# A graph network of four stages: byte addresses worked out once, more columns fetched by the queues, and ACT's rows between the steps of the edge network

## The chip, the core and the metric

The kernel runs on one core of a Trainium2 chip. The metric is the device time of one execution in microseconds, less is better. Of the core's engines the text speaks of TensorE (PE), VectorE (DVE), ScalarE (ACT), GpSimd (POOL) and SyncE (SP). An engine can also issue DMAs from its instruction stream; the profile shows what ACT and SP issue as ACTq and SPq.

## What is computed

The graph has 12,500 nodes of 64 features and 212,500 edges, ordered by their target. Four graph layers follow one another, each with a residual and a layer norm. Every layer fetches for each edge the row of its source node, weighs it, and sums over the edges of each target:

```python
# 1: degrees of src and dst, then a weighted sum
w = inv_sqrt_out[edge_src] * inv_sqrt_in[edge_dst]
h_out = segment_sum(h[edge_src] * w[:, None], edge_dst)
# 2: attention with a softmax over the edges of a target
attn = leaky_relu(a_src[src] + a_dst[dst] + edge_attr @ W_edge)
out = segment_sum(h[src] * softmax(attn), dst)
# 3: a plain sum
agg = segment_sum(x[src], dst)
# 4: keys and values from both nodes and a network over 64 edge scalars
h = silu(silu(edge_scalars @ W_fc1 + b_fc1) @ W_fc2 + b_fc2); w = h @ W_fc3 + b_fc3
kv2 = ((msg_src[edge_src] + msg_dst[edge_dst]) * edge_attr * w) @ W_kv + b_kv
attn = segment_sum(v * softmax(q[edge_dst] . k), edge_dst)
```

## The kernel before

The edges lie on 128 partitions, 1664 to a partition. They are worked in 26 chunks (CHUNKS) of 64 columns (STEP); a column is 128 edges, one of each partition, so it needs 128 rows of the node table. Sums over equal targets are running scans along the columns on DVE; a short carry phase (L747) then joins the partitions, and a phase over the nodes ends each stage.

**Fetching.** POOL fetches a column by one indirect DMA: `gather_ring` (L298) in stages one and three, `gather_chunk` (L655) in stages two and four. SP, and in stages one to three ACT, fetch the last column or the last two of a chunk in another way, `near_column` (L268): it loads the 128 node numbers into registers, 32 at a time (L272), and issues one DMA for each row (L275), whose address is worked out by a register instruction ahead of it, since the register holds a row number and not a byte offset. DVE waits for all columns of a chunk before it scans it.

**Stage one** (`first_phase`, L347) has a ring of six buffers (RING). Chunks 0 to 4 (RAW) are fetched from the input x before the degrees are known, by POOL alone; DVE counts degrees by one-hot products with PE meanwhile, then SP writes the scaled table and waits for it, and only then fetches columns, one for each chunk 5 to 24. Its loop (`store_ring`, L332) stores a scanned chunk and fetches the column of the chunk four further on; its two buffers of numbers are filled by load_near (L388). ACT fetches a column from chunk 10 on, and fills scratch memory with zeros (L614). The last chunk has no such columns and is added column by column (`add_columns`, L327).

**Stage two** (`attention_phase`, L1099) has two buffers, and one column by SP and one by ACT for each chunk. ACT also takes the exponentials (L1231, L1233).

**Stage three** (`sum_phase`, L660) has a ring of four (RING3). Beside it runs the edge network of stage four, `network_extra` (L1329): ACT takes activations in three layers (L1362, L1368, L1375), eight steps of 512 for a chunk, and stores the weights. Only when all 26 chunks of it are done does ACT fetch columns, for chunks 9 to 24. SP fetches one column of each chunk 0 to 24.

**Stage four** (`transformer_phase`, L1593) has two buffers. PE turns the rows together with the query rows (L1844, L1847), which frees the buffer for POOL; DVE multiplies (L1744), PE forms keys and values (L1859), DVE scans. SP, in this order for each chunk: the numbers of the chunk two further on (L1633, L1634), its weights (L1637), its column (L272, L275), then the store of the running sums (L1665). ACT waits for that store before it writes into the same buffer (L1810).

Stages two and four, the network and the scans over a head (`softmax_scans`, L1086) run in hardware loops over pairs of chunks, with the last pair apart.

Of the kernel before, what the change touches and what calls it, by code (L numbers as in the profile page):

```python
# [23 lines left out]
U32 = mybir.dt.uint32  # L24
ALU = mybir.AluOpType
# [3 lines left out]
P = 128  # L29
# [4 lines left out]
STEP = 64  # L34
# [23 lines left out]
NEAR, NEAR3 = 10, 9  # L58
LOADS = 32
# [114 lines left out]
class FirstTiles:  # L174

    def __init__(self, m):
# [5 lines left out]
        self.near = m.sb("near", [1, 4, P], U32)  # L182
# [85 lines left out]
def near_column(eng, kind, nc, number, out, table, sem):  # L268


    for q in range(0, P, LOADS):
        _, at = nc.values_load_multi_w_load_instructions(number[:, q:q + LOADS], engines=[kind], min_val=0,  # L272
                                                         max_val=NPAD - 1, skip_runtime_bounds_check_because=IN_RANGE)
        for k in range(LOADS):
            eng.dma_start(out[q + k:q + k + 1, :], table[ds(at[k], 1), :]).then_inc(sem, 16)  # L275


def sp_column(sp, nc, number, out, table, sem):
    near_column(sp, mybir.EngineType.SP, nc, number, out, table, sem)


def act_column(act, nc, number, out, table, sem):
    near_column(act, mybir.EngineType.Activation, nc, number, out, table, sem)


def columns_before(ch, ring, first, last):


    return sum(first <= n < last for n in range(ch % ring, ch + 1, ring))
# [57 lines left out]
def first_phase(nc, io, g, dram):  # L347
    with ExitStack() as stack:
# [17 lines left out]
        s_near = [m.sem(f"near_in{n}") for n in range(4)]  # L366
        s_by_sp, s_by_act = [m.sem(f"by_sp{k}") for k in range(RING)], [m.sem(f"by_act{k}") for k in range(RING)]
# [4 lines left out]
        def _(sp):  # L372
            sp.dma_start(t.src[:, :], io["src"][:, 0:COLS]).then_inc(s_src, 16)
            sp.dma_start(x[:, :, :], node_view(io["x"])).then_inc(s_x, 16)

            sp.wait_ge(s_counts, 1)
# [9 lines left out]
            def load_near(n):  # L386
                if n < CHUNKS - 1:
                    sp.dma_start(t.near[:, n % 2, :], io["near"][:, n * P:(n + 1) * P]).then_inc(s_near[n % 2], 16)  # L388

            for n in (RAW, RAW + 1):  # L390
                load_near(n)
            sp.wait_ge(s_store, 16 * PARTS)

            def fetch(ch):

                n = ch + RING - 2
                if RAW <= n < CHUNKS - 1:
                    k = n % RING
                    sp.wait_ge(s_near[n % 2], 16 * ((n - RAW) // 2 + 1))
                    if n >= RING:  # L400
                        sp.wait_ge(s_out[k], 16 * (n // RING))
                        sp.wait_ge(s_scan, n - RING + 2)
                    sp_column(sp, nc, t.near[:, n % 2, :], rows[:, k, STEP - 1, :], dram["table0"], s_by_sp[k])
                    load_near(n + 2)
# [4 lines left out]
        def _(pool):  # L409
# [11 lines left out]
            for ch in range(CHUNKS):  # L421
# [8 lines left out]
                cols = STEP - (RAW <= ch < CHUNKS - 1) - (NEAR <= ch < CHUNKS - 1)  # L430
                gather_ring(pool, ch, RING, rows, io["x"] if ch < RAW else dram["table0"], t.src, cols, s_rows, s_tail)

        @block.vector
        def _(dve):
# [16 lines left out]
            nc.vector.tensor_scalar(hist["minus_lo"][:, :], hist["lo"][:, :], -1.0, 0.5, ALU.mult, ALU.add).then_inc(s_low, 1)  # L451
            dve.wait_ge(s_turn, 1)
# [82 lines left out]
            for ch in range(CHUNKS - 1):  # L535
# [16 lines left out]
                by_sp, by_act = columns_before(ch, RING, RAW, CHUNKS - 1), columns_before(ch, RING, NEAR, CHUNKS - 1)  # L552
                dve.wait_ge(s_rows[k], 16 * (STEP * (ch // RING + 1) - by_sp - by_act))
                if ch >= RAW:
                    dve.wait_ge(s_by_sp[k], 16 * P * by_sp)
                if ch >= NEAR:
                    dve.wait_ge(s_by_act[k], 16 * P * by_act)
# [6 lines left out]
        def _(act):  # L564
# [15 lines left out]
            def load_near(n):  # L580
                if n < CHUNKS - 1:
                    act.dma_start(t.near[:, 2 + n % 2, :], io["near"][:, (CHUNKS + n) * P:(CHUNKS + n + 1) * P]
                                  ).then_inc(s_near[2 + n % 2], 16)

            for n in (NEAR, NEAR + 1):
# [1459 lines left out]
```

## Time and profile before

| | us |
|---|---|
| median of 3 runs | 9265.57 (9264.4 to 9266.26) |
| the profiled execution, its own time | 9267.57 |
| its span | 9265.8 |
| POOL busy | 6804.5 (73%) |
| DVE busy | 4906.0 (53%) |
| PE busy | 2695.0 (29%) |
| ACT busy | 937.6 (10%) |

Busy time counts only work of an engine itself: the instructions that load registers and issue DMAs are not in it, so SP has no share at all and ACT's queue work is not in its 10%. For these the timeline of the queue is read. Idle time put down to "issue" is time in which an engine waited for nothing that the profile shows. The stages end by the timeline at about 2073, 4400, 6560 and 8998 us, with carry and node phases behind each.

### The profile page before, as it was taken

The page shows a single profiled execution, that of the slowest core. Times are in us where ns is not written, and L with a number is a line of the kernel's source. Part 1 is how long each engine was busy: PE and PEld are TensorE (multiplying, and loading weights), DVE is VectorE, ACT ScalarE, POOL GpSimd, SP SyncE. Part 2 cuts the span into 40 slices and gives each one's busy share as a digit, 9 for nine tenths or more (in the row PEclk, how much of TensorE's full clock was granted, in tenths as well). Part 3 has the DMA queues.
Part 4 walks back from the last instruction along what each step waited for, and adds up shares of the span by engine and source line. Part 5 has one row for each costly group of instructions (what it writes and reads, how often), then busy time and mean ns, then how long its engine had stood idle before and what let it go on. Part 6 is the DMA issues. An engine that isn't in the chain of part 4 may idle for free. (4 is left out here: it accounts for less than half of the span.)

```text
span 9265.8 us, 124035 instructions
## 1 busy us (share of the span) xinstructions
PE 2695.0 (29%) x14951; PEld 1890.7 (20%) x14951; DVE 4906.0 (53%) x13853; ACT 937.6 (10%) x1712; POOL 6804.5 (73%) x7109
## 2 busy tenths in 40 slices
PE   5533221001000000000199400000135666666661
PEld 4422111001000000000033100000023444444441
DVE  9999664222233333333512222222258999899984
ACT  5300000000000000000277300000010000000000
POOL 7777777777777777776677777777757777777764
PEclk9999999996555555555599755555567777777775
DMA  1244333351232222222356422222234444434431
GB/s 47 68 137 135 111 111 111 118 176 59 50 80 71 71 68 71 68 70 60 110 209 228 145 64 55 64 55 55 59 92 151 142 142 140 136 130 138 134 111 55
DMA packets 406783, 948.87 MB, mean 102 GB/s; under 512 B 182998, under 2 KB 203671, under 8 KB 378676
## 3 DMA queue, kind: packets, MB, share of 16 engines
q0 software_dynamic: 227200, 240.97, 13.6%
q1 hardware_dynamic: 91160, 357.93, 10.3%
q10 hardware_dynamic: 87710, 343.96, 9.9%
q14 instruction: 692, 5.67, 0.2%
q8 instruction: 21, 0.34, 0.0%
HBM read 503.61 MB, written 438.68 MB: 102 GB/s over the span
## 5 line engine op out<-in xcount | busy, mean ns | idle before, releaser
L655 POOL DMA_INDIRECT edges_rows<-table,edges_idx x3250 | 3076.1, 946 | 994.8 <-issue 994.5
L298 POOL DMA_INDIRECT edges_rows<-x,edges_src x1623 | 1531.4, 944 | 521.8 <-issue 494.9
L298 POOL DMA_INDIRECT first_rows<-table,first_src x1309 | 1256.0, 959 | 400.9 <-issue 399.0
L311 DVE TENSOR_TENSOR_SCAN edges_rows<-edges_keep,edges_rows 128x64 f32<-128x64 f32 x1600 | 386.2, 329 | 1578.8 <-DMA edges_rows<-x,edges_src 1578.8
L742 DVE TENSOR_TENSOR_SCAN edges_at<-edges_factors,edges_at 128x64 f32<-128x64 f32 x3432 | 845.3, 332 | 0.0
L311 DVE TENSOR_TENSOR_SCAN first_rows<-first_flags,first_rows 128x64 f32<-128x64 f32 x1600 | 385.8, 327 | 594.0 <-issue 546.4
L1194 DVE TENSOR_TENSOR edges_delta<-edges_rows,edges_at 128x256 f32<-128x256 f32 x26 | 11.1, 427 | 1241.2 <-DMA edges_rows<-table,edges_idx 1241.2
L1255 PE MATMUL edges_score<-edges_w_edge,edges_attr 128*128 128x32 f32 x416 | 93.9, 402 | 1930.9 <-DMA edges_attr<-in_e 1930.9
L157 PE MATMUL first_count<-first_oh_lo,first_oh_hi 128*98 128x128 bf16 x3328 | 404.2, 315 | 809.9 <-DVE first_oh_lo L131 809.9
L857 PE MATMUL carry_ps<-g_ident,carry_both 128*68 128x128 f32 (+1 forms) x10 | 3.0, 421 | 2042.9 <-DVE carry_rpk L803 2042.9
L1844 PE MATMUL edges_turned<-g_ident,edges_rows 128*128 128x128 f32 x1664 | 483.9, 380 | 311.5 <-DMA edges_rows<-table,edges_idx 221.2
L1859 PE MATMUL edges_keys<-edges_w_kv,edges_weight 128*128 128x128 f32 x1664 | 405.3, 332 | 485.6 <-DVE edges_weight L1744 484.1
L157 PEld LDWEIGHTS first_count<-first_oh_lo,first_oh_hi 128*98 128x98 bf16 x3328 | 360.3, 202 | 853.8 <-DVE first_oh_lo L131 853.8
L1255 PEld LDWEIGHTS edges_score<-edges_w_edge,edges_attr 128*128 128x128 f32 x416 | 90.6, 330 | 1934.2 <-issue 1934.2
L742 DVE TENSOR_TENSOR_SCAN edges_run<-edges_falls,edges_run,edges_rows 128x64 f32 x1664 | 438.1, 336 | 32.7 <-issue 16.3
L1847 PE MATMUL edges_turned<-g_ident,edges_at 128*64 128x128 f32 x3328 | 441.0, 351 | 0.0
L742 DVE TENSOR_TENSOR_SCAN edges_run<-edges_factors,edges_run 128x64 f32<-128x64 f32 x1728 | 428.8, 330 | 0.0
L857 PEld LDWEIGHTS carry_ps<-g_ident,carry_both 128*68 128x68 f32 (+1 forms) x10 | 1.1, 152 | 2044.2 <-DVE carry_rpk L803 2044.1
L1859 PEld LDWEIGHTS edges_keys<-edges_w_kv,edges_weight 128*128 128x128 f32 x1664 | 308.2, 231 | 530.9 <-DVE edges_weight L1744 498.7
L1844 PEld LDWEIGHTS edges_turned<-g_ident,edges_rows 128*128 128x128 f32 x1664 | 310.0, 233 | 474.7 <-issue 392.4
L131 DVE TENSOR_TENSOR first_oh_lo<-first_iota,first_flags 128x1408 bf16<-128x1408 bf16 (+1 forms) x208 | 405.1, 1948 | 0.0
L298 POOL DMA_INDIRECT first_rows<-in_x,first_src x320 | 309.1, 966 | 100.9 <-issue 97.2
(299 smaller groups left out, 6051.9 us busy)
## 6 DMA issues: line engine op xcount, KB each, us to landing
run_softmax<-edges_run SPq DMA_DIRECT2D x52, 2304.0 KB
at_dst<-first_zeros ACTq DMA_DIRECT2D x26, 4224.0 KB
edges_at<-at_dst ACTq DMA_DIRECT2D x26, 4224.0 KB
edges_rows<-table SPq DMA_DIRECT2D x3328, 0.3 KB
edges_rows<-table ACTq DMA_DIRECT2D x3328, 0.3 KB
edges_attr<-in_e ACTq DMA_DIRECT2D x26, 2048.0 KB
weight<-edges_weight ACTq DMA_DIRECT2D x26, 2048.0 KB
edges_weight<-weight SPq DMA_DIRECT2D x26, 2048.0 KB
```

What stands on the lines that cost most here:

```text
L131: nc.vector.tensor_tensor(hist["oh_lo"][:, s, 0:own, :], hist["iota"][:, :].unsqueeze(1).to_broadcast([P, own, P]), bc(lo, P), ALU.is_equa ...
L157: last = nc.tensor.matmul(hist["count"][0:HI, c0:c0 + P], hist["oh_hi"][:, s, u, :], hist["oh_lo"][:, s, u, :], start=False, stop=False, s ...
L298: pool.indirect_dma_start(out=rows[:, k, u, :], out_offset=None, in_=table, in_offset=bass.IndirectOffsetOnAxis(ap=src[:, ch * STEP + u:ch ...
L311: last = nc.vector.tensor_tensor_scan(out=line, data0=keep, data1=line, initial=rows[:, (ch - 1) % ring, STEP - 1, f:f + 1] if ch else 0.0 ...
L655: pool.indirect_dma_start(out=rows[:, slot, u, 0:width], out_offset=None, in_=table, in_offset=bass.IndirectOffsetOnAxis(ap=idx[:, slot, u ...
L742: return nc.vector.tensor_tensor_scan(out=flat[:, ds(f + rw, STEP, rw)], data0=keep, data1=dflat[:, ds(df, STEP, dw)], initial=flat[:, ds( ...
L857: last = nc.tensor.transpose(ps[0:sums, n * P:(n + 1) * P], both[:, plane, :], g["ident"][:, :])
L1194: step(nc.vector.tensor_tensor(fall, rows[:, h, :, FEAT:FEAT + HEADS], at[:, h, 1:STEP + 1, :], ALU.add))
L1255: last = nc.tensor.matmul(score[:, h, k * 8 * HEADS:(k + 1) * 8 * HEADS], attr[:, h, k, :], w_edge[:, :], start=True, stop=True)
L1844: nc.tensor.matmul(out, rows[:, h, j:j + 2, :].rearrange("p a f -> p (a f)"), g["ident"][:, :], start=True, stop=False, skip_group_check=True)
L1847: last = nc.tensor.matmul(out[a * FEAT:(a + 1) * FEAT, :], at[:, h, 1 + j + a, FEAT:2 * FEAT], g["ident"][:, :], start=False, stop=a == 1, ...
L1859: last = nc.tensor.matmul(bank[:, i % 2, k * P:(k + 1) * P], weight[:, h, 4 * i + k, :], w_kv[:, part * P:(part + 1) * P], start=True, sto ...
```

## The change

1. DVE multiplies the node numbers once, at the start, by the bytes of a row (a shift by 8, and a product with 4 x 72 for the wider table of stage two); SP stores both lists in memory. `near_rows` takes a byte view of the table, so that a register holds the offset itself.
2. Columns are dealt out by three functions. SP takes a second column in every chunk with ch % 4 == 3 in all stages, and in stage one also the column of chunks 0 to 3 and two of chunk 4, from the input x and before it waits for the counts. ACT takes a second one where ch % 6 == 5 in stages one and two, one for each chunk 0 to 24 in stage three, and none in stage four, as before. POOL's columns become 1615, 1602, 1608 and 1632, from 1629, 1612, 1623 and 1638.
3. In stage three ACT fetches 16 rows of a column after each of the eight steps of the network.
4. All hardware loops are written out.

```diff
-def near_column(eng, kind, nc, number, out, table, sem):
-    for q in range(0, P, LOADS):
-        _, at = nc.values_load_multi_w_load_instructions(number[:, q:q + LOADS], engines=[kind], min_val=0,
-                                                         max_val=NPAD - 1, skip_runtime_bounds_check_because=IN_RANGE)
-        for k in range(LOADS):
-            eng.dma_start(out[q + k:q + k + 1, :], table[ds(at[k], 1), :]).then_inc(sem, 16)
+def by_sp(stage, ch):
+    if ch == CHUNKS - 1 and stage in (1, 3):
+        return 0
+    if stage == 1 and ch < RAW:
+        return 1 + (ch == RAW - 1)
+    return 1 + (ch % 4 == 3)
+
+def by_act(stage, ch):
+    if ch == CHUNKS - 1 and stage in (1, 3) or stage == 1 and ch < NEAR or stage == 4:
+        return 0
+    return 1 + (ch % 6 == 5 and stage < 3)
+
+def by_pool(stage, ch):
+    return STEP - by_sp(stage, ch) - by_act(stage, ch)
+
+def near_rows(eng, kind, nc, number, out, table, sem, first, count):
+    width = out.shape[1]
+    flat = table.rearrange("n f -> (n f)").bitcast(U8)
+    rows = out.bitcast(U8)
+    _, at = nc.values_load_multi_w_load_instructions(number[:, first:first + count], engines=[kind], min_val=0,
+                                                     max_val=(NPAD - 1) * 4 * width, skip_runtime_bounds_check_because=IN_RANGE)
+    for k in range(count):
+        eng.dma_start(rows[first + k:first + k + 1, :], flat[ds(at[k], 4 * width)].unsqueeze(0)).then_inc(sem, 16)
...
# stage one, SP
+            sp.dma_start(t.offset[:, 1, :], io["near"]).then_inc(s_number, 16)
+            sp.wait_ge(s_offset, 2)
+            for n, name in enumerate(("offset_sum", "offset_softmax")):
+                sp.dma_start(dram[name].rearrange("(n p) -> n p", p=P), t.offset[:, n, :]).then_inc(s_offsets, 16)
...
+            for n in range(RAW):
+                fetch_near(n)
             sp.wait_ge(s_counts, 1)
...
# stage one, DVE
+            dve.wait_ge(s_number, 16)
+            nc.vector.tensor_single_scalar(t.offset[:, 0, :], t.offset[:, 1, :], 8, ALU.logical_shift_left).then_inc(s_offset, 1)
+            dve.wait_ge(s_offset, 1)
+            nc.vector.tensor_scalar(t.offset[:, 1, :], t.offset[:, 1, :], float(4 * ATT), None, ALU.mult).then_inc(s_offset, 1)
...
# stage three, ACT
-            work["act"](act)
             act.wait_ge(s_near, 16)
-            for n in range(NEAR3, CHUNKS - 1):
-
-                act.wait_ge(s_out[n % RING3], 16 * (n // RING3))
-                act.wait_ge(s_scan, n - RING3 + 2)
-                act_column(act, nc, near[:, (CHUNKS + n) * P:(CHUNKS + n + 1) * P], rows[:, n % RING3, STEP - 2, :], table,
-                           s_by_act[n % RING3])
+
+            def start(n):
+                if n < CHUNKS - 1 and n >= RING3:
+                    act.wait_ge(s_out[n % RING3], 16 * (n // RING3))
+                    act.wait_ge(s_scan, n - RING3 + 2)
+
+            def fetch(n, piece):
+                if n < CHUNKS - 1:
+                    act_rows(act, nc, near[:, number_row(n, by_sp(3, n)):number_row(n, by_sp(3, n) + 1)],
+                             rows[:, n % RING3, STEP - by_sp(3, n) - 1, :], table, s_by_act[n % RING3], piece * PIECE, PIECE)
+
+            work["act"](act, start, fetch)
...
# network_extra, ACT, in each step q of a chunk
+                if q < SUBS:
+                    fetch(ch, q)
...
# stage four, SP
                     sp.wait_ge(s_number[h], 16 * (c + 2))
-                    sp.sem_inc(s_pass, 1)
-                    sp_column(sp, nc, near[:, h, :], rows[:, h, STEP - 1, :], dram["table3"], s_by_sp[h])
+                    fetch(ch + 2, h)
```

The rows below are the instruction order of one engine: line, operation, output<-inputs, shape, and xN where N equal ones follow each other. Before, on SP, the start of its columns in stage one: the last work on the table, the numbers of two chunks (L388), the stores of two chunks (L337), then the first column, whose rows are pairs of a register instruction (ISA) and a DMA.

```order
L384 DMA table<-first_x 128x896 x7
L388 DMA first_near<-in_near 1x128 x2
L337 DMA run_sum<-first_rows 128x4096 x2
L272 TENSOR_LOAD first_near
L275 ISA
L275 DMA first_rows<-table 1x64
```

Now, on SP, from its first instruction: the numbers, the two lists of offsets, and the first column of chunk 0 from in_x.

```order
L413 DMA first_src<-in_src 128x1664
L414 DMA first_x<-in_x 128x6272
L416 DMA first_offset<-in_near 104x128
L419 DMA offset_sum<-first_offset 104x128
L419 DMA offset_softmax<-first_offset 104x128
L424 DMA first_near<-offset_sum 1x256 x2
L311 TENSOR_LOAD first_near
L314 DMA first_rows<-in_x 1x256 x32
```

SP's first columns moved ahead of the counts, and the register instruction between the DMAs is gone.

Before, on ACT in stage three, the beginning of the network's first chunk (edges_pre is what PE made): activations follow each other.

```order
L1362 ACTIVATE edges_hid<-edges_pre,edges_bias 128x512
L1366 REGISTER_ALU
L1368 ACTIVATE edges_hid<-edges_pre,edges_bias 128x512
L1362 ACTIVATE edges_hid<-edges_pre,edges_bias 128x512
L1366 REGISTER_ALU
L1368 ACTIVATE edges_hid<-edges_pre,edges_bias 128x512
L1373 ISA
L1375 ACTIVATE edges_weight<-edges_pre,edges_bias 128x512
```

Now, on ACT at the same place (L1429, L1435, L1442 are the three layers).

```order
L1429 ACTIVATE edges_hid<-edges_pre,edges_bias 128x512
L1435 ACTIVATE edges_hid<-edges_pre,edges_bias 128x512
L311 TENSOR_LOAD edges_near
L314 DMA edges_rows<-x 1x256 x16
L1429 ACTIVATE edges_hid<-edges_pre,edges_bias 128x512
L1435 ACTIVATE edges_hid<-edges_pre,edges_bias 128x512
L1442 ACTIVATE edges_weight<-edges_pre,edges_bias 128x512
L311 TENSOR_LOAD edges_near
```

A load of 16 offsets and 16 row DMAs came between the third layer of one step and the first layer of the next.

Before, on SP in stage four, after the loop's branch: numbers, weights, then the column; the store follows the column.

```order
L1079 UNCONDITIONAL_BRANCH
L1079 ISA
L1633 ISA
L1633 DMA edges_idx<-in_src 128x64
L1634 ISA
L1634 DMA edges_near<-in_near 1x128
L1657 ISA
L1637 ISA
L1637 DMA edges_weight<-weight 128x4096
L1660 ISA
L272 TENSOR_LOAD edges_near
```

Now, on SP at the corresponding place, the end of a chunk with one column and the head of the next.

```order
L314 DMA edges_rows<-table 1x256 x32
L1740 DMA run_softmax<-edges_run 128x4608
L1703 DMA edges_idx<-in_src 128x64
L1704 DMA edges_near<-offset_sum 1x384
L1708 DMA edges_weight<-weight 128x4096
L311 TENSOR_LOAD edges_near
L314 DMA edges_rows<-table 1x256 x32
```

The branch and the register instructions are gone; the pair L311 and L314 stands four times in a chunk of one column and eight times in a chunk of two, ahead of the store L1740.

## Rows read from the trace of the kernel before

**Rows 1.** The page: busy time of the engines, and the costliest group.
```profile
PE 2695.0 (29%) x14951; PEld 1890.7 (20%) x14951; DVE 4906.0 (53%) x13853; ACT 937.6 (10%) x1712; POOL 6804.5 (73%) x7109
...
L655 POOL DMA_INDIRECT edges_rows<-table,edges_idx x3250 | 3076.1, 946 | 994.8 <-issue 994.5
```
**Rows 2.** Windows in stages one to four, POOL: length, busy us (instructions), PEclk, DMA, GB/s.
```profile
829.00:1988.00 1159.00, 875.83 (x929) 1.00 0.38 120
2350.00:4367.00 2017.00, 1525.76 (x1610) 0.50 0.28 69
4592.00:6536.00 1944.00, 1469.05 (x1557) 0.65 0.35 109
7029.00:8997.00 1968.00, 1488.09 (x1575) 0.73 0.41 136
```
**Rows 3.** Windows, the same columns, DVE in stage four.
```profile
7029.00:8997.00 1968.00, 1804.51 (x5857) 0.73 0.41 136
```
**Rows 4.** Timeline of POOL: start, us, what [idle before <-releaser].
```profile
499.69 0.94 POOL L298 DMA_INDIRECT first_rows<-table,first_src  x1 [1.84 <-DVE first_rows L311]
```
**Rows 5.** Instructions of L275 and L272 on SP: count, ns min/median/max, first and last start.
```profile
L275 SPq FUSED_REGOPS  x12416: 37/37/46, 505.3 to 8960.6; - x198
...
L275 SPq MOVE first_rows<-table x2560: 29/29/29, 505.4 to 2011.9; - x197
L275 SPq DMA_DIRECT2D first_rows<-table x2560: 224/225/1202, 505.5 to 2012.0; - x197
...
L272 SPq TENSOR_LOAD <-first_near x80: 2054/2146/7501, 499.3 to 1996.7; - x80
```
**Rows 6.** Timeline of SP's queue, stage one.
```profile
361.77 0.39 SPq L377 DMA_DIRECT2D count_src<-first_counts  x1
...
1261.76 66.57 SPq L275 DMA_DIRECT2D first_rows<-table  x128
...
1335.91 66.53 SPq L275 DMA_DIRECT2D first_rows<-table  x128
...
1944.65 67.53 SPq L275 DMA_DIRECT2D first_rows<-table  x128
```
**Rows 7.** Timeline of DVE, stage one: its start, last scan and last additions.
```profile
11.28 0.88 DVE L455 CAST first_turned<-first_spread 64x512 bf16<-64x512 f32 x2 [0.83 <-PE first_spread L622]
...
2013.31 15.58 DVE L311 TENSOR_TENSOR_SCAN first_rows<-first_flags,first_rows 128x64 f32<-128x64 f32 x64 [58.52 <-issue]
...
2028.92 10.51 DVE L327 SCALAR_TENSOR_TENSOR first_rows<-first_rows,g_keep 128x64 f32<-128x64 f32 x32
...
2070.11 2.53 DVE L327 SCALAR_TENSOR_TENSOR first_rows<-first_rows,g_keep 128x64 f32<-128x64 f32 x8 [7.48 <-DMA first_rows<-table,first_src]
```
**Rows 8.** Timelines of SP's queue, ACT's queue and DVE, stage two.
```profile
3009.74 60.18 SPq L275 DMA_DIRECT2D edges_rows<-table  x128
...
3056.89 62.01 ACTq L275 DMA_DIRECT2D edges_rows<-table  x128
...
4369.75 0.42 DVE L1194 TENSOR_TENSOR edges_delta<-edges_rows,edges_at 128x256 f32<-128x256 f32 x1 [47.42 <-DMA edges_rows<-table,edges_idx]
```
**Rows 9.** Window of the edge network in stage three, ACT, columns as in rows 2.
```profile
4591.00:5215.00 624.00, 441.37 (x636) 0.96 0.63 222
```
**Rows 10.** Timelines of SP's queue and ACT, then waits (us, times, longest), stage four.
```profile
7797.85 60.03 SPq L275 DMA_DIRECT2D edges_rows<-table  x128
7858.08 0.39 SPq L1665 DMA_DIRECT2D run_softmax<-edges_run  x1
7866.19 0.37 SPq L1633 DMA_DIRECT2D edges_idx<-in_src  x1
...
7953.20 1.28 ACT L1810 ACT_TABLE_LOAD   x1 [20.98 <-DMA run_softmax<-edges_run]
...
ACT edges_run L1810 <- DMA run_softmax<-edges_run: 251.2, 13, 20.6
...
DVE edges_run L1734 <- issue: 73.9, 11, 7.7
```

More of the change, by code:

```diff
@@ new lines, in by_sp, with so_far @@
+def by_sp(stage, ch):
[10 more added lines that the diff above has]
+    return STEP - by_sp(stage, ch) - by_act(stage, ch)
+def so_far(by, stage, ch, ring):
+    return sum(by(stage, n) for n in range(ch % ring, ch + 1, ring))
@@ L286, in columns_before @@
-def columns_before(ch, ring, first, last):
-    return sum(first <= n < last for n in range(ch % ring, ch + 1, ring))
+    for first in range(0, P, LOADS):
+        act_rows(act, nc, number, out, table, sem, first, LOADS)
 def gather_ring(pool, ch, ring, rows, table, src, cols, s_rows, s_tail):
@@ L689, in fetch @@
                         sp.wait_ge(s_scan, n - RING3 + 2)
-                    sp_column(sp, nc, near[:, n * P:(n + 1) * P], rows[:, k, STEP - 1, :], table, s_by_sp[k])
+                    for i in range(by_sp(3, n)):
+                        sp_column(sp, nc, near[:, number_row(n, i):number_row(n, i + 1)], rows[:, k, STEP - 1 - i, :], table, s_by_sp[k])
             for ch in range(1 - RING3, 0):
@@ L1216, in chunk @@
                 softmax_scans(dve, nc, run[:, h, :, :], falls[:, :, :], grow, rows[:, h, :, :], s_scan)
-            with dve.Fori(0, CHUNKS // 2) as c:
-                for h in range(2):
-                    chunk(c, h)
+            for ch in range(CHUNKS):
+                chunk(ch // 2, ch % 2)
         @block.scalar
@@ L1225, in _, with fetch @@
             act.wait_ge(s_near, 16)
-            act_column(act, nc, near[:, CHUNKS * P:(CHUNKS + 1) * P], rows[:, 0, STEP - 2, :], dram["table1"], s_by_act[0])
+            def fetch(ch, h):
+                for i in range(by_act(2, ch)):
+                    k = by_sp(2, ch) + i
+                    act_column(act, nc, near[:, number_row(ch, k):number_row(ch, k + 1)], rows[:, h, STEP - 1 - k, :], dram["table1"],
+                               s_by_act[h])
+            fetch(0, 0)
             def chunk(c, h, last):
@@ L1240, in chunk @@
                     act.sem_inc(s_pass, 1)
-                    act_column(act, nc, near[:, ds((CHUNKS + 1 + ch) * P, P)], rows[:, 1 - h, STEP - 2, :], dram["table1"],
-                               s_by_act[1 - h])
-            every_chunk(act, chunk)
+                    fetch(ch + 1, 1 - h)
+            every_chunk(chunk)
         @block.tensor
@@ L1341, in network_extra, with act @@
     s_act = [m.sem(f"act{i}") for i in range(3)]
-    def act(act):
+    def act(act, start, fetch):
         for i in range(3):
@@ L1381, in chunk @@
                 act.dma_start(attr[:, h, :, :], io["e64"][:, ds((ch + 2) * CP, CP), :]).then_inc(s_attr[h], 16)
-        every_chunk(act, chunk)
+        for ch in range(CHUNKS):
+            chunk(ch // 2, ch % 2, ch >= CHUNKS - 2)
         for h in range(2):
@@ L1645, in _, with fetch @@
                 load_weight(h, h)
+            def fetch(ch, h):
+                for i in range(by_sp(4, ch)):
+                    sp_column(sp, nc, near[:, h, i, :], rows[:, h, STEP - 1 - i, :], dram["table3"], s_by_sp[h])
             for h in range(2):
                 sp.wait_ge(s_number[h], 16)
-                sp_column(sp, nc, near[:, h, :], rows[:, h, STEP - 1, :], dram["table3"], s_by_sp[h])
+                fetch(h, h)
             def chunk(c, h, last):
```

239 lines of the change are left out of this document (125 added, 114 removed).

## The prediction, before the changed kernel ran

> **What bounds the kernel now.** I began with the page's shares: GpSimd (POOL) is busy 6804.5 of 9265.8 us, more than any other engine, and the idle time ahead of its gathers is put down to "issue", 994.5 of 994.8 us for the two softmax stages [rows 1]. Then the windows: in the long stretches of the four stages POOL issues 929, 1610, 1557 and 1575 gathers in 1159, 2017, 1944 and 1968 us, which is 1.248, 1.253, 1.249 and 1.250 us each [rows 2]. It is the same pace everywhere, so POOL waits for nothing there, and a column taken from it is worth 1.25 us **as long as no other engine becomes later**. VectorE (DVE) has room in stages one to three; in stage four it works 1804.5 of 1968 us [rows 3]. The one wait of POOL for a buffer in its rings is 1.84 us at 499.69, for the scan of chunk 1 [rows 4].
>
> The engine that matters next is SP, which fetches one column of each chunk row by row. In stage one a column repeats every 1335.91 - 1261.76 = 74.15 us [rows 6], against POOL's 62 x 1.248 = 77.4 us for the rest of a chunk: SP is nearly as full as POOL. It needs no buffer to come free: the scans of the last chunks begin when SP's column lands (SP's last row ends at 2012.2, the scan of chunk 24 begins at 2013.31 after 58.52 idle, [rows 6, 7]). POOL still ends the stage: the last additions wait for its gather and end at 2072.6 [rows 7].
>
> **The price of a row.** Before, a row by SP is FUSED_REGOPS 37, MOVE 29 and DMA 225 ns [rows 5]. In stage two, where nothing holds it, 128 rows and the three loads between them take 60.18 us [rows 8]; less 3 x 2.15 [rows 5] that is 0.42 a row, so some 40 ns lie between instructions. The new kernel loads byte offsets, so FUSED_REGOPS goes with its gap: 37 + 40 = 77 ns less, 0.335 a row. The MOVE isn't in the instruction order of either kernel; it comes with every such DMA, so I keep it (if it goes too, 69 ns more). In stage one the same span is 66.57 us [rows 6], 6.4 more: some ten rows wait about 0.95 us each for the queue while the zero fills run. Those get no faster, so an SP column saves 118 x 0.077 = 9.1 us there and 9.9 elsewhere. A second column in a chunk costs 4 loads of 2.15 and 128 x 0.335 = 51.5, say 52 us.
>
> **Stage one.** POOL loses 14 columns. Six are of chunks 0 to 4, whose end is given by DVE and the counts, not by POOL: at 499.69 POOL waits for a scan anyway [rows 4], so they bring nothing. The other eight bring 8 x 1.25 = 10. SP's six early columns (6 x 52 = 312 us) begin near 20 us and end before the counts at 361.8 [rows 6], so they are hidden. DVE's wait for the numbers, ahead of its histogram (first such step at 11.28, [rows 7]), holds all behind it by 0 to 5 us, since they queue behind the load of x; I take 3. SP from chunk 5 on: 20 columns each 9.1 faster, -182; five second columns (chunks 7, 11, 15, 19, 23), +260; its end moves from 2012.2 to 2012.2 + 3 + 260 - 182 = 2093. Then the scan of chunk 24 (15.6 us) and 64 additions of 0.328 us [rows 7], 21 us, which can't start before it: 2093 + 1 + 15.6 + 21 = 2131, against 2072.6. **Stage one: +58 us.** The bound passes from POOL to SP. The step hangs on the row: 10 ns either way on some 3,200 rows move it by 32 us. Bounds: -7 (SP keeps up: -10 + 3), which needs the column by about 2028, a row of 0.313; and +95, if the extra column costs the 60 us of an old one.
>
> **Stage two.** 10 columns less, -12.5. ACT's second column at chunks 5, 11, 17 and 23 makes its round about 106 instead of 56 us (62.01 before, [rows 8]). DVE waited 47.42 us for gathers at 4369.75 [rows 8], which absorbs most of that; by ACT's surplus of 21 us in each normal round it is late by some 37, 23 and 9 us in the following chunks, while POOL is still gathering the next buffer. At the end about 10 us of lateness remain from chunk 23. Loops written out save about 1.5 at the last scans. **-4 us** (-14 to +8).
>
> **Stage three.** 15 columns less, -18.7. ACT's column now sits between the network's steps. The network alone ran 26 chunks in 624 us with ACT busy 441 [rows 9], 24 us each. The column adds 8 loads of 16 registers (half of 2.15, with a gap 1.4) and 128 rows of 0.325: 11 + 42 us. Wholly in a row that is 77 us, POOL's pace exactly; but the activations run on the engine while its queue goes on issuing, so 60 to 75. TensorE and the weights it makes are needed only in stage four, so they have time. I take **-19 us** (-19 to +300, see the rivals).
>
> **Stage four.** 6 columns less, -7.5. SP's store of the running sums is issued only after the column (7797.85 to 7858.08, [rows 10]), and ACT waits for that store (20.98 us at 7953.20, 251.2 in 13 cases, [rows 10]). A second column delays the store by 52 us every fourth chunk; as single ones get 10 us shorter, ACT and with it DVE come some 18 us late there. PE's turning of the rows frees POOL's buffer, and lies 40 us ahead, so POOL does not stall; of the tail 0 to 8 us remain. The jump of a loop cost SP 7866.19 - 7858.47 = 7.7 us [rows 10] and DVE 73.9 us in 11 places [rows 10]; that goes and covers part of it. **-2 us** (-20 to +25).
>
> On this last row a rule bears. The Trainium skill, "Runtime: NRT & Kernel Launch", section "Instruction fetch mechanics", says that a taken branch breaks the sequential prefetch, so that kernels prefer full unrolling. The trace agrees: 7.7 us of SP at the loop's end. By that rule alone stage four would gain what the branches cost, up to 73.9 us, were DVE its bound; the windows show POOL as the bound there, so the rule moves slack only. The same page (same section) says that a TENSOR_LOAD into registers costs some 200 ns a register; 32 would be 6.4 us. By it the five extra columns of stage one would cost 17 us more each, +85. The row says 2.1 us for 32 [rows 5], 66 ns each, and the measurement decides.
>
> **Sum**: 58 - 4 - 19 - 2 = +33 us on the profiled run's 9267.57 us (span 9265.8 and 1.8 around it): 9301. That run is 2 us above the median of 9265.57, on which I put it: **9299 us**.
>
> **The rivals.** A: SP keeps up in stage one. It needs a row of 0.313 us or less; with the MOVE gone as well a row is 0.266. Then POOL bounds all stages: -7, -14 (the shorter double column of ACT leaves no tail), -19 and -5, together -45 or a little less: 9225. For it: SP's gaps are 40 ns by subtraction only, and 22 ns suffice. Against it: MOVE stands with each of the 2560 rows as each DMA does [rows 5]. 0.32.
> M: between the two, a row of 0.316 to 0.328: stage one +5 to +45, near 9265. 0.16.
> B: my forecast, on the slower side: SP becomes the bound of stage one because its extra columns (260 us) outweigh what its rows save (182). From a row of 0.323 us on the whole is slower than before. 9299, its own range 9275 to 9350. 0.44.
> C: ACT in stage three does not hold POOL's pace. If its queue waits at rows as SP's did in stage one (6 us a column) and activations and rows alternate strictly, its round is 77 + 6 = 83 to 91 us against 77: 25 x 6 to 14 us more, +150 to +350 in place of -19: 9450 to 9650. It decides from a round of 77 us on. For it: 24 + 11 + 42 reaches that without any stall. Against it: ACT's 441 of these 624 us are engine time beside which the queue may issue. 0.08.
>
> **The chances.** 0.2% (18.5 us) is about what a measurement of this kernel can tell from no change. Faster: A, 0.32. Within: M, 0.16. Slower: B and C, 0.52. Eight in ten: from A's lower end, 9215, to B with the stage-four bound and a dearer extra column, 9299 + 27 + 37 and some more, 9390; C and the edges of A lie outside. The two signs are nearly even, so B's own range, 9275 to 9350, stands beside it.
>
> **What would show it.** In the profile after: SP's FUSED_REGOPS at the rows gone, MOVE there or not, and a row's distance (0.335 or not); SP's cycle in stage one, 65 single and 117 double; the end of the last SP row of stage one near 2093 (2028 or less is A), with DVE's last scan just behind it and POOL finished 50 us earlier. In stage three POOL's gathers at 1.25 us without waits (C: waits for s_scan or the stores, DVE waiting for ACT's rows). In stages two and four POOL at 1.25 us and the carry as far behind the last gather as before. I am wrong above all if the stalls of SP's rows in stage one change with its pace, since I took them as fixed.

## The result, and the profile after

The changed kernel takes 9317.14 us (median of 5 runs, 9315.66 to 9318.37) against 9265.57: a ratio of 1.0056, 95% interval 1.0041 to 1.0071. It is slower, by 52 us; 9299 was forecast. The sign and nearly the size came out, but not by the way that was forecast, as the stages show. The page of the kernel after (busy time; then the costliest group):

```profile
PE 3132.5 (34%) x14951; PEld 2021.8 (22%) x14951; DVE 4883.7 (52%) x13855; ACT 859.7 (9%) x1678; POOL 6754.1 (73%) x7064
...
L714 POOL DMA_INDIRECT edges_rows<-table,edges_idx x3234 | 3056.1, 945 | 1084.0 <-issue 984.1
```

Against [rows 1] POOL has 45 instructions fewer and 50.4 us less to do, yet its idle time ahead of L714 grew from 994.8 to 1084.0 us, and the growth is not "issue". Its waits over the whole kernel name it (engine, line, what it waited for: us, times, longest):

```profile
POOL edges_rows L714 <- DMA edges_idx<-in_src: 99.3, 7, 30.6
```

These are the node numbers of POOL's own gathers, which SP's queue loads. There was no such wait before. POOL's gathers in windows of the four stages, columns as in [rows 2]:

```profile
829.00:1988.00 1159.00, 875.78 (x929) 1.00 0.45 124
2345.00:4427.00 2082.00, 1510.55 (x1598) 0.50 0.30 66
4664.00:6590.00 1926.00, 1455.07 (x1544) 0.69 0.41 111
7040.00:8990.00 1950.00, 1473.83 (x1562) 0.71 0.42 135
```

Stages one, three and four run at 1.247 to 1.248 us a gather (1.248 to 1.250 by [rows 2]); in stage two it is 1.303, from 1.253. Cut at POOL's first gather of a stage and its first instruction of the carry phase behind it, the time divides so:

| us | before | after | difference | forecast |
|---|---|---|---|---|
| stage one, from the start | 2076.7 | 2068.6 | -8.1 | +58 |
| stage two | 2059.1 | 2138.6 | +79.5 | -4 |
| stage three | 2034.1 | 2015.5 | -18.6 | -19 |
| stage four | 2104.2 | 2095.8 | -8.4 | -2 |
| carry and node phases | 991.7 | 996.9 | +5.2 | 0 |

In the last line, 7.3 us are added ahead of stage four, where POOL's first gather waits 12.9 us for its numbers; before, it stood 2.1 us there.

SP's queue in stage one, in the last four rounds (to set beside [rows 6]; a row of x256 is a double column), and then the last scan and the last additions on DVE ([rows 7]):

```profile
1741.28 50.91 SPq L314 DMA_DIRECT2D first_rows<-table  x128
...
1798.56 103.16 SPq L314 DMA_DIRECT2D first_rows<-table  x256
...
1907.80 55.44 SPq L314 DMA_DIRECT2D first_rows<-table  x128
```
```profile
1988.24 15.58 DVE L350 TENSOR_TENSOR_SCAN first_rows<-first_flags,first_rows 128x64 f32<-128x64 f32 x64 [58.53 <-DMA first_rows<-table,first_src]
...
2061.98 2.53 DVE L366 SCALAR_TENSOR_TENSOR first_rows<-first_rows,g_keep 128x64 f32<-128x64 f32 x8 [7.43 <-DMA first_rows<-table,first_src]
```

SP's last row ends at 1963.24, not at 2093. The last scan no longer waits for SP but for POOL's gathers ("first_src" in the releaser), so POOL bounds stage one.

In stage two, this is the path to the longest wait. ACT's queue, DVE, SP's queue and POOL in order of time:

```profile
2734.73 106.91 ACTq L314 DMA_DIRECT2D edges_rows<-table  x256
```
```profile
2842.84 0.42 DVE L1255 TENSOR_TENSOR edges_delta<-edges_rows,edges_at 128x256 f32<-128x256 f32 x1 [86.63 <-DMA edges_rows<-table]
```
```profile
2869.58 0.36 SPq L1203 DMA_DIRECT2D run_softmax<-edges_run  x1
2869.99 0.45 SPq L1205 DMA_DIRECT2D edges_idx<-in_src  x1
...
2877.86 100.62 SPq L314 DMA_DIRECT2D edges_rows<-table  x256
2978.53 0.36 SPq L1203 DMA_DIRECT2D run_softmax<-edges_run  x1
2978.94 0.42 SPq L1205 DMA_DIRECT2D edges_idx<-in_src  x1
```
```profile
2986.92 0.94 POOL L714 DMA_INDIRECT edges_rows<-table,edges_idx  x1 [30.58 <-DMA edges_idx<-in_src]
```

ACT fetches two columns of chunk 5. DVE's first step on that chunk waits 86.63 us for them instead of the usual 48 ([rows 8]), and so its scan ends late. SP waits for that scan; then it stores chunk 5, loads the numbers of chunk 7 and fetches the two columns of chunk 7 in one go, 100.62 us. Only behind these stand the numbers of chunk 8, and POOL, which was done with chunk 7 at 2956.3, stands still until they land. The same 30.6 us come back at 3957.4 (chunks 17, 19 and 20); three more waits in between and behind are of 6.8, 9.3 and 8.1 us.

### The profile page after: what moved, and what is told of

Read it like the earlier page. It is cut to its first block and busy times, and to the rows that moved or that the text cites. A ratio compares the mean times of both kernels' runs of the same rounds, so it can differ in the third digit from the quotient of the medians.

```text
span 9315.4 us, 108980 instructions
## 1 busy us (share of the span) xinstructions
PE 3132.5 (34%) x14951; PEld 2021.8 (22%) x14951; DVE 4883.7 (52%) x13855; ACT 859.7 (9%) x1678; POOL 6754.1 (73%) x7064
## 5 line engine op out<-in xcount | busy, mean ns | idle before, releaser
L714 POOL DMA_INDIRECT edges_rows<-table,edges_idx x3234 | 3056.1, 945 | 1084.0 <-issue 984.1
L337 POOL DMA_INDIRECT edges_rows<-x,edges_src x1608 | 1517.2, 944 | 517.1 <-issue 490.4
L337 POOL DMA_INDIRECT first_rows<-table,first_src x1301 | 1248.1, 959 | 408.5 <-issue 396.7
L1919 PE MATMUL edges_turned<-g_ident,edges_rows 128*128 128x128 f32 x1664 | 511.1, 399 | 418.8 <-DMA edges_rows<-table,edges_idx 418.8
L1475 PE MATMUL edges_pre<-edges_hid,edges_fc 128*128 128x512 f32 x416 | 361.4, 965 | 775.0 <-ACT edges_hid L1429 774.9
L1922 PE MATMUL edges_turned<-g_ident,edges_at 128*64 128x128 f32 x3328 | 462.4, 366 | 0.0
L804 DVE TENSOR_TENSOR_SCAN edges_run<-edges_falls,edges_run,edges_rows 128x64 f32<-128x64 f32 x1664 | 411.7, 327 | 3.8
L1481 PE MATMUL edges_pre<-edges_hid,edges_fc 128*128 128x512 f32 x416 | 364.4, 977 | 91.9 <-ACT edges_hid L1435 91.9
L1934 PE MATMUL edges_values<-edges_w_kv,edges_weight 128*128 128x128 f32 x1664 | 383.9, 319 | 0.0
```

Of the source, the lines that this page charges most:

```text
L337: pool.indirect_dma_start(out=rows[:, k, u, :], out_offset=None, in_=table, in_offset=bass.IndirectOffsetOnAxis(ap=src[:, ch * STEP + u:ch ...
L714: pool.indirect_dma_start(out=rows[:, slot, u, 0:width], out_offset=None, in_=table, in_offset=bass.IndirectOffsetOnAxis(ap=idx[:, slot, u ...
L804: return nc.vector.tensor_tensor_scan(out=flat[:, ds(f + rw, STEP, rw)], data0=keep, data1=dflat[:, ds(df, STEP, dw)], initial=flat[:, ds( ...
L1475: nc.tensor.matmul(pre[1][:, r % 2, :], w[1][:, :], hid[0][:, r % 2, :], start=True, stop=True).then_inc(s_mm[1], 1)
L1481: nc.tensor.matmul(pre[2][:, r % 2, :], w[2][:, :], hid[1][:, r % 2, :], start=True, stop=True).then_inc(s_mm[2], 1)
L1919: nc.tensor.matmul(out, rows[:, h, j:j + 2, :].rearrange("p a f -> p (a f)"), g["ident"][:, :], start=True, stop=False, skip_group_check=True)
```

## Experiments

The edits are of the changed kernel, unless another is named; `...` marks what is left out, wait conditions and index limits that go with the lines shown. Stage times are cut as in the table above. A kernel marked "one run" was timed once; the others are medians of 4 to 10 runs.

**ACT's second columns in stage two taken away.**

```diff
-    return 1 + (ch % 6 == 5 and stage < 3)
+    return 1 + (ch % 6 == 5 and stage == 1)
```

> The changed kernel, but in stage two ACT takes one column of each chunk (POOL 4 more). Theory: the +80 us of stage two come where ACT's second column (chunk n = 5, 17) delays the scan of n, and SP, released by that scan, starts its own second column of chunk n + 2 (7, 19), behind which the numbers of chunk n + 3 stand; POOL's five waits for these numbers, 85 us, vanish, and the tail of 50 shrinks to 40. Stage two from 2139 to about 2059 - 7 = 2048 to 2052 us, the whole from 9317 to 9225 to 9232. Rival: SP's second column alone (100.6 us and more than a chunk of POOL, 77) starves POOL of numbers; then its waits stay, 30 us at each second column, and the whole stays above 9280.

Measured: 9228.26 us, ratio to the kernel before 0.996 (0.9946 to 0.9975). POOL's waits in stage two:

```profile
POOL carry_row L846 <- SPq L815: 36.9, 1, 36.9
...
POOL edges_rows L714 <- DMA edges_idx<-in_src: 0.9, 1, 0.9
```

In the changed kernel these were 50.2 and 86.4. Stage two is 2338.8 to 4386.0, 2047.2 us, and the theory had 2048 to 2052. SP's second columns are all there (102.20 us at 2839.55), so they alone starve nobody.

**SP's second columns in stage two taken away, ACT's kept.**

```diff
-    return 1 + (ch % 4 == 3)
+    return 1 + (ch % 4 == 3 and stage != 2)
```

> The changed kernel, but in stage two SP takes one column of each chunk (POOL 6 more); ACT's second ones stay. Theory (the two second columns together make the wait): POOL's waits for numbers vanish or are below 10 us in all, tail 45 to 50, stage two 2139 - 85 + 7 = 2061 us, the whole near 9240. Rival (ACT's second column alone is at fault): the waits of 30 us at chunks 8 and 20 stay, the whole near 9320.

Measured: 9233.74 us (one run). The wait for numbers is 1.0 us, with ACT's 106 us columns in place; the wait ahead of the carry stays at 49.3 us, as in the changed kernel, and is 36.9 without ACT's second columns. Stage two takes 2061.5 us, 2.4 more than before: that is close to the case that the prediction had worked out. Neither second column alone makes POOL wait for numbers; both together cost it 85 us.

**ACT's second columns two chunks away from SP's.**

```diff
-    return 1 + (ch % 6 == 5 and stage < 3)
+    return 1 + (ch % 6 == (5 if stage == 1 else 4) and stage < 3)
```

> The changed kernel with ACT's second columns of stage two at chunks 4, 10, 16 and 22 in place of 5, 11, 17 and 23, so that none stands two chunks ahead of one of SP's (3, 7, 11, ...), nor in the same one. Theory (a wait arises only where the two second columns follow each other by two chunks or coincide): POOL's waits for numbers, 85 us, vanish with all 4 columns still taken from it; stage two 2139 - 85 - 5 = 2048 us with a tail of 37 to 45, the whole 9223 to 9231. Rival (any second column of ACT costs POOL its wait once SP has second ones too): 20 us or more of waits stay, the whole above 9245.

Measured: 9282.79 us, 1.0019 (1.001 to 1.0029). The theory in its narrow form falls:

```profile
POOL edges_rows L714 <- DMA edges_idx<-in_src: 58.2, 6, 21.3
POOL carry_row L846 <- SPq L815: 39.0, 1, 39.0
```

The longest waits are shorter (20 and 21 in place of 31 us) and stand at the same chunks, 8 and 20. After ACT's column of chunk 4 SP issues its stores at 2791.76 and 2857.96, 66 us apart where POOL's pace is 77: it makes good 11 us in a round, and runs straight into its second column at 2866.32 still late. So it isn't the distance of two chunks that counts. What fits both kernels is how late SP is when its long round begins.

**SP's second column one round later.** The changed kernel issues the store, the numbers and both columns of chunk n + 2 in one round; here the second one waits until the store and the numbers of the next round are out.

```diff
-                    fetch(ch + 2, h)
+                    fetch(ch + 1, 1 - h, 1)
+                    fetch(ch + 2, h, 0)
...
```

> The changed kernel, all its columns kept; in stage two SP's second column of a chunk is issued one round later, behind the store, the numbers and the edge attributes of the next chunk and ahead of that chunk's first column. Theory (POOL waits only because the numbers stand behind two columns, 100.6 us, on SP): POOL's waits for numbers fall from 85 us to 10 or less and stage two from 2139 to about 2055, the whole to 9230 to 9240. Rival (the chain passes through DVE: what arrives late is the chunk's data, and the numbers only follow the scan): the second column now comes still later for its own chunk, DVE waits for SP's rows, POOL's waits turn from numbers to scans of the same size or more, the whole above 9290.

Measured: 9292.93 us, 1.003 (1.0018 to 1.0041). POOL's waits for numbers in stage two are 62.5 us. They are neither gone nor changed into waits for scans:

```profile
2938.74 0.36 SPq L1203 DMA_DIRECT2D run_softmax<-edges_run  x1
2939.15 0.43 SPq L1205 DMA_DIRECT2D edges_idx<-in_src  x1
...
2947.10 100.31 SPq L314 DMA_DIRECT2D edges_rows<-table  x256
3047.46 0.36 SPq L1203 DMA_DIRECT2D run_softmax<-edges_run  x1
3047.87 0.51 SPq L1205 DMA_DIRECT2D edges_idx<-in_src  x1
```

The edit was badly chosen: the second column of one chunk now stands beside the first of the next, and between two loads of numbers there are again 256 rows. The wait comes a round later (21.0 us at 3056.1) instead of 30.6 at 2986.9. It took away 24 us and tells nothing for either theory beyond that.

**The same with ACT's single columns**, the edit of s2_act_single on top:

```diff
-    return 1 + (ch % 6 == 5 and stage < 3)
+    return 1 + (ch % 6 == 5 and stage == 1)
```

> As s2_split, with ACT's single columns in stage two as in s2_act_single (9228 us, no waits of POOL for numbers). Theory: there is nothing left for the split to bring, 9224 to 9232. Rival as for s2_split: the later second column costs even without ACT's, above 9240.

Measured: 9225.2 us, 0.9958 (0.9942 to 0.9975), the same as without the split.

**More second columns by SP in stage two, ACT's single.**

```diff
-    return 1 + (ch % 4 == 3)
+    return 1 + (ch % 3 == 2 if stage == 2 else ch % 4 == 3)
```

> As s2_act_single (ACT's single columns in stage two, 9228 us, POOL never waits there for numbers), but in stage two SP takes a second column in every third chunk (2, 5, ..., 23: 8 in place of 6; POOL 2 fewer). SP's rounds are 58 and 111 us: three chunks 227 against POOL's 3 x 77 = 231, so SP catches up before the next. Theory (only a late start of SP's double round makes POOL wait): no waits for numbers, -2.5 us, 9223 to 9229. Rival (the margin of 4 us in three chunks is eaten by waits for the scans): waits of 5 to 20 us at some chunks, 9240 to 9330.

Measured: 9215.62 us, 0.9947 (0.993 to 0.9964), the fastest of all. Stage two takes 2044.4 us, 2.7 less than with six second columns, which is two columns of POOL (2.5), and no waits: SP's double round by itself is hidden even in every third chunk. Of the whole difference to 9228.26 another 9 us lie at the start of stage four, where POOL's first gather waited 3.9 in place of 12.8 us for its numbers. With the change's columns in stage four this wait is 12.7 to 12.9 us in some kernels and 3.7 to 3.9 in others, without a pattern that I can name, so the last 9 us are not shown to come from the edit.

**The columns dealt out as before**, with byte offsets, written-out loops and ACT's rows between the network's steps.

```diff
     if stage == 1 and ch < RAW:
-        return 1 + (ch == RAW - 1)
-    return 1 + (ch % 4 == 3)
+        return 0
+    return 1
...
-    if ch == CHUNKS - 1 and stage in (1, 3) or stage == 1 and ch < NEAR or stage == 4:
+    if ch == CHUNKS - 1 and stage in (1, 3) or stage == 1 and ch < NEAR or stage == 3 and ch < 9 or stage == 4:
         return 0
-    return 1 + (ch % 6 == 5 and stage < 3)
+    return 1
...
```

> The changed kernel with the columns dealt out as before the change (1629, 1612, 1623 and 1638 by POOL, none by SP ahead of the counts); byte offsets, written-out loops and ACT's rows between the network's steps stay. On whether SP's rows in stage one stall: theory 1, they stall while SP's store and ACT's zero fill are issued within 1.5 us of each other, which both queues' equal cycles brought about before (208 rows above 400 ns, 147 us of excess; 83 rows and 45 us in the changed kernel, whose SP cycle of 57 or 109 us drifts against ACT's): here both have one column a chunk, so they run in step again, over 90 us of excess. Theory 2, the register instructions ahead of the rows (their count) made the stalls: then 45 us or less. Either way SP's row pitch is 322 ns. The whole: POOL bounds every stage, 9265 - 5 to + 5.

Measured: 9266.07 us (one run; before 9265.57). So byte offsets, written-out loops and the new place of ACT's rows change nothing together: they make room on the queues, and the path runs through POOL. Stage three took 2034.5 us (2034.1 before) with the network stretched from some 600 to 1800 us. SP's pitch, the time from one row DMA to the next, is 322 ns. In stage one 88 rows are slow, over 400 ns, and their time above the usual 228 ns adds up to 48 us. Theory 2 has that number, but theory 1 isn't refuted by it: the two queues did not run in step, since SP's round (56 to 60 us) is now mostly shorter than ACT's (64 to 71). The next experiment decides.

**The register instruction back ahead of each row**, columns as in the change.

```diff
-            nc.vector.tensor_single_scalar(t.offset[:, 0, :], t.offset[:, 1, :], 8, ALU.logical_shift_left).then_inc(s_offset, 1)
+            nc.vector.tensor_single_scalar(t.offset[:, 0, :], t.offset[:, 1, :], 6, ALU.logical_shift_left).then_inc(s_offset, 1)
...
-    flat = table.rearrange("n f -> (n f)").bitcast(U8)
+    flat = table.rearrange("n f -> (n f)")
...
```

> The changed kernel, but the lists in memory hold element offsets, so each row needs one register instruction again; columns dealt out as in the change. Row pitch 408 ns on SP in place of 322. Stage one: SP's rows from chunk 5 on are 3200, 86 ns each, so its last row moves from 1963 to about 2238 us if the stalls stay at 45 us (theory 1: the cycles still drift), to 2340 if they return to 147 (theory 2). Stage one is then bound by SP and ends at 2238 + 1 + 16 + 21 = 2275, +207 us over the changed kernel's 2068. Stage two: second columns of 122 and 128 us make POOL's waits for numbers longer, +60 to +150. Stage four: a second column of 122 us, +10 to +100. The whole 9600 to 9850. If the row address costs nothing on the way that sets the end (rival), it stays at 9317.

Measured: 10033.09 us (one run), more than any expectation. The register instruction is one of 33 ns, and the pitch 392 ns, 70 over 322:

```profile
L314 SPq ALU_OP  x16128: 32/33/48, 20.1 to 9738.4; - x200
```

Stage one takes 2339.5 us: SP's last row ends at 2297.6, so SP bounds it. Of its 3200 rows there 223 are slow, with 161 us of excess, against 83 and 45 in the changed kernel with the same columns and so the same change between single and double rounds. That is theory 2. Stage two is 2281 (+142), stage three 2102 (+86, not foreseen: POOL waits 75 us there for buffers whose store is late), stage four 2313 (+217, twice what I allowed: two columns take SP 120 us against POOL's 77, and POOL waits 29 to 39 us for numbers at each of the six). POOL's waits for numbers are 450.2 us in 16 places, stages two and four together. With the change's deal of columns 70 ns a row are worth 716 us; with the old deal the 86 ns saved were worth nothing.

**The same with the byte view.**

```diff
-        eng.dma_start(rows[first + k:first + k + 1, :], flat[ds(at[k], 4 * width)].unsqueeze(0)).then_inc(sem, 16)
+        eng.dma_start(rows[first + k:first + k + 1, :], flat[ds(at[k] * 4, 4 * width)].unsqueeze(0)).then_inc(sem, 16)
```

> As row_op_back (lists hold element offsets, one register instruction ahead of each row), but the rows keep the byte view of the changed kernel (256 elements of a byte in place of 64 of four). It tells what made SP's rows stall behind ACT's zero fills in stage one. They stalled 148 us in all before and 133 in row_op_back, 45 in the changed kernel and 48 with its columns dealt out as before. Theory A, the register instruction ahead of the rows (or the slower pace) makes them stall: 120 us or more of excess here too, stage one ends near 2340 us as in row_op_back. Theory B, the element of four bytes does: 60 us or less here, stage one ends near 2260. A row's pitch is 392 ns either way, and the whole within 100 us of row_op_back's 10033.

Measured: 10032.51 us (one run), stage one 2340.6, 227 slow rows on SP with 164 us of excess. (The 133 us of row_op_back that this expectation and the next name count its rows up to 2076 us alone; SP goes on to 2297.6, and in all it is 161.) The element size is not it; the register instruction, or the pace that it sets, is. These two are not told apart by any run.

**The zero fills behind ACT's columns.** As row_op_back, but ACT's 26 fills are issued after its last column of stage one.

```diff
-                z = STEP // ZROWS
-                act.dma_start(wide[:, ch * z:(ch + 1) * z, :], zero_row.to_broadcast([P, z, ZROWS * QROW])).then_inc(s_zeros, 16)
+            z = STEP // ZROWS
+            for ch in range(CHUNKS):
+                act.dma_start(wide[:, ch * z:(ch + 1) * z, :], zero_row.to_broadcast([P, z, ZROWS * QROW])).then_inc(s_zeros, 16)
```

> As row_op_back (10033 us, stage one bound by SP), but ACT issues its 26 zero fills of 4.2 MB behind its columns of stage one instead of one for each chunk; all memory is still filled. Theory: the fills hold SP's rows; of the 133 us of excess on SP's rows in stage one less than 30 stay, and SP's last row and the last scan move 100 us ahead (SP's last row from 2297 to about 2200). The whole is longer by what the fills then take by themselves, 109 MB, some 300 to 500 us less that 100. Rival: the rows stall for another reason (SP's own store, POOL's gathers): over 90 us of excess stay and the last row stands above 2270.

Measured: 10152.59 us (one run), as the fills now take their time at the end. But of SP's rows in stage one only 9 are slow, 6 us of excess in place of 161, and SP is done with the last one at 2129.86 in place of 2297.64:

```profile
2071.83 57.99 SPq L314 DMA_DIRECT2D first_rows<-table  x128
2129.88 17.10 SPq L376 DMA_DIRECT2D run_sum<-first_rows  x4
```

That is 168 us, 155 of them excess; SP's register loads, which take 291 us in place of 305, account for the rest. So the fills make the rows stall.

**Ten second columns in stage one**, on top of ACT's single columns in stage two.

```diff
-    return 1 + (ch % 4 == 3)
+    return 1 + (ch % 2 == 1 if stage == 1 else ch % 4 == 3)
```

> As s2_act_single (9228 us, stage one ending at 2068), but in stage one SP takes a second column in every second chunk from 5 on (10 second columns in place of 5, POOL 5 fewer). Theory, the mechanism of the prediction: SP's round is 57 us single and 109 double, 83 on average, above POOL's 76; so SP bounds the stage: its last row moves from 1963 by 5 x 52 = 260 to 2223, the scan and the additions follow (1 + 16 + 21), and the stage ends near 2261, +193; the whole 9228 + 193 = 9421. Rival: the ring of six buffers and POOL's share hide it, 5 columns of 1.25 are gained and the whole is 9222.

Measured: 9435.82 us (one run). SP's last row ends at 2246.21 and stage one at 2288, +219.6 to the forecast +193:

```profile
2065.71 118.63 SPq L314 DMA_DIRECT2D first_rows<-table  x256
...
2190.54 55.67 SPq L314 DMA_DIRECT2D first_rows<-table  x128
2246.26 16.99 SPq L376 DMA_DIRECT2D run_sum<-first_rows  x4
```

The mechanism that the prediction put into stage one exists; it just needs more columns than the change has.

**Seven second columns in stage one**, on top of ACT's at 4, 10, 16 and 22 in stage two (9282.79).

```diff
-    return 1 + (ch % 4 == 3)
+    return 1 + (ch % 3 == 2 if stage == 1 else ch % 4 == 3)
```

> As s2_act_even, and in stage one SP takes a second column in every third chunk (5, 8, ..., 23: seven in place of five). SP's last row stands at 1963 us in the changed kernel, 105 before POOL's end; two columns of 52 move it to 2067 - 13 (5 instead of 7 first) or so: three rounds of 57 + 57 + 109 = 223 us against POOL's 230, so it should keep up, the last scan at 2068 and the additions right behind at 2106 if it ends as late as that: then stage one +38 us and the whole 9261 (theory: the end counts, not the average). If SP is released early enough that its last row is at 2030 or less, 2.5 us are gained and the whole is 9220.

Measured: 9338.7 us, 1.0081 (1.0067 to 1.0095). SP's last row ends at 2090.4 and the stage at 2132.3, +63.7 to +38 that I gave. I had reckoned with rounds of 57, 57 and 109 us, 223 in all and under POOL's 230. By the starts of the rows they were 60, 58 and 112, then 61, 55 and 127: 231 and 243 (in the last, one column took 64.9 us, while ACT, done with its own columns at 1979.9, issued its last fills one behind the other). SP never caught up, and two more second columns moved its end by 127 us.

## Why the prediction was right, and where not

**The sign and size, right by a different sum.** The forecast was +33; measured were +52. Two steps failed by 66 and 84 us in opposite directions, so that the total came out slower and near the forecast is luck: stage one, which was to bring the loss, brought a gain, and the loss came in stage two, where a small gain was forecast.

**Price of a row: right in kind, low in size.** FUSED_REGOPS went and MOVE stayed, as forecast. The pitch is 322 ns, not 335, and was 408 before: 86 ns less, not 77: the gaps between the instructions of a row went from 117 to 65 ns, 52 less where I took 40, and the DMA took 3 longer. On 3200 rows the 13 ns below the forecast are some 40 us of SP's time in stage one. The prediction's own figures did not agree here: 0.42 less 0.077 is 0.343, while its 0.335 adds two instructions and two gaps of 40 ns. And 2093 to 2028 over 3200 rows asks for a row of 0.315, not 0.313; the rows of rival M, 0.316 to 0.328, give -3 to +36 for stage one, not +5 to +45.

**Stage one: the step that failed is "those get no faster"** (ten rows of each column wait about 0.95 us while the zero fills run). I took 6.4 us a column as fixed. Summed over the rows of stage one, the excess of SP's slow rows fell from 148 to 45 us, 103 less. With the 40 above that is 143 us for the 130 by which SP's last row came early (1963 in place of 2093); the difference of 13 I have not traced. The pitch alone would have left the last row near 2052, behind the 2028 that rival A needs, so the stalls decided. That the fills cause them, and that they return with the register instruction, is shown (row_op_late_fill, row_op_back); how is not. So rival A came true there, POOL bounds the stage, and -8.1 stands where its -7 stood. The prediction had named this as what would make it wrong. The rest of the step held: six early columns of SP were hidden (last row at 325.6, the counts at 364.4, 2.6 later than in [rows 6]) and brought nothing, and POOL's chunk 6 began 2.2 us later (501.89), against 3.

**Stage two: the step that failed is the list of what is queued.** I followed ACT's second column through DVE, and the experiment without SP's second columns bears that out: with only ACT's four columns less its terms make -5 + 10 - 1.5 = +3.5, and 2.4 were measured. One part was off: behind ACT's double column DVE's steps stand 66 us apart (2842.8 and 2908.9) against POOL's 77, so that 11 us are made good in a round, where I took 14. But SP's second columns of the same stage (100.6 us against POOL's 77) were only counted as a gain, not as something behind which POOL's numbers stand. SP's slack absorbs one long round, and it absorbs a late start, but not both. POOL waited 86.4 us for numbers in six places, which accounts for the +83.5 us of difference.

**Stage three: right**, -18.6 measured, -19 forecast. ACT's first round went from 4675.7 to 4738.1, 62 us, inside the 60 to 75 given; rival C stayed away.

**Stage four: right in its mechanism**, -8.4 measured, -2 forecast: the tail that I had allowed did not come (57.9 us between POOL's last gather and the carry, 56.6 before), and the written-out loop brought no time of its own (columns_before: 2105.2, before 2104.2).

The rule on taken branches (the Trainium skill, "Runtime: NRT & Kernel Launch", "Instruction fetch mechanics") agrees with the trace in its local part (DVE's 73.9 us of [rows 10] shrank to 2.0 after), and the whole of it was slack, as the experiment with the columns as before shows. A load of 32 registers took 2.13 us here again, against the 200 ns for each that the same section of the Trainium skill gives.

## What to carry to other kernels

When work is moved onto a queue, list for each instruction behind it who waits for it; a longer piece on queue A and a longer piece on queue B may each fit into the slack, and fail together, because both draw on the same one. Check a deal of work at its end and after its latest start, not by its average round. And making a queue's steps cheaper was worth nothing by itself here (9266.07 to 9265.57 us), but it decided what the next deal of work costs (716 us more with the dearer step).

## What the runs showed of the hardware

A register instruction of 33 ns ahead of a DMA costs 70 ns of the queue's time (392 to 322 ns a row), one of 37 ns (two operations) 86 (408 to 322). While ACT's queue has a fill of 4.2 MB under way, some row DMAs of SP's queue take about 1 us each, up to 1.2, instead of 228 ns; without the fills 6 of 161 us of this excess were left. Before, with the register instruction ahead of the row, SP's rows lost 7 us behind most fills and ACT's 2 to 8; in the changed kernel, without it, SP's mostly lost 0 to 3 and ACT's 3 to 16. Over stage one ACT's excess rose from 73 to 130 us, which nobody waited for. Why the stall moves from one queue to the other is not settled. The element size was looked at and is not it; nor is the distance between fill and store: for 15 of the fills before, issued 1 to 42 us behind SP's last store, SP's excess was 6.0 to 7.6 us.
